# Graph attention over 8192 x 8192 edges: look-ahead masks, a ring of 5 in-place weight tiles, half of the edge codes on GpSimd, 12 of 64 blocks on ScalarE, tail groups of 6, 4 and 2 row tiles

**Profiler page.** The page is one execution under the profiler, slowest core; times in us unless marked ns, Lnnn a source line. Parts: engine busy times, 40 slices in busy tenths (PEclk is TensorE's granted clock), DMA queues, the critical chain, the costliest instruction groups (busy, mean ns, idle before and its releaser), DMA issues.

```text
span 1337.5 us, 21944 instructions
## 1 busy us (share of the span) xinstructions
PE 1100.6 (82%) x8724; PEld 445.4 (33%) x8766; DVE 1227.0 (92%) x1229; ACT 1146.5 (86%) x1073; POOL 142.7 (11%) x107
## 2 busy tenths in 40 slices
PE   2507677889888898989888998989888988999996
PEld 1402222333333333333333333333333333433331
DVE  6979999999999999999999999999999999988663
ACT  5859998999899998999899998999899998787663
POOL 0010000020000400041000400041000400030021
PEclk9858998999999999999999999999999999999998
DMA  9588886676665766666666766666666764341000
GB/s 252 192 303 295 296 301 227 226 248 229 219 233 210 252 233 221 222 236 234 217 241 206 252 222 219 228 233 241 220 230 216 243 225 152 126 142 64 1 13 4
DMA packets 55030, 278.25 MB, mean 208 GB/s; under 512 B 21136, under 2 KB 21136, under 8 KB 22160
## 3 DMA queue, kind: packets, MB, share of 16 engines
q1 hardware_dynamic: 53616, 272.66, 58.4%
q0 software_dynamic: 1312, 4.20, 1.0%
HBM read 274.74 MB, written 2.10 MB: 207 GB/s over the span
## 4 chain that ended last, share of the span: by engine, by line
ACT 37%; issue 22%; DVE 20%; PE 16%; DMA 4%; POOL 0%; DVEq 0%; ACTq 0%; another core or an unknown queue 0%; SPq 0%; POOLq 0%
ACT weights L356 20%; DVE expo L572 14%; ACT codes L342 10%; PE acc L754 8%; PE dens L766 5%; DMA adj_buf<-in_adj 3%; DVE dump L535 3%; PE masked_ps L738 3%; ACT masked_ps L365 3%; ACT codes L310 1%; DVE chunk_max L535 1%; ACT weights L352 1%; ACT s_rows L316 1%; ACT sumsT L377 1%; PE aux L707 0%
## 5 line engine op out<-in xcount | busy, mean ns | idle before, releaser
L356 ACT ACTIVATE weights<-expo,s_cols 128x1024 f32<-128x1024 f32 (+1 forms) x534 | 551.2, 1048 | 136.0 <-DVE expo L572 123.4
L572 DVE SCALAR_TENSOR_TENSOR expo<-u_rows,v_cols,masked_ps 128x1024 f32<-128x1024 f32 (+1 forms) x534 | 596.3, 1155 | 46.0 <-PE masked_ps L738 43.5
L535 DVE CUSTOM_DVE_ANT_0 dump<-s_rows,codes 128x2048 uint8<-128x2048 bf16 x256 | 590.9, 2308 | 37.6 <-ACT codes L342 37.0
L754 PE MATMUL acc<-weights,ent 128*64 128x512 f32 x2048 | 508.7, 612 | 85.9 <-ACT weights L356 70.5
L342 ACT ACTIVATE codes<-adj_buf 128x2048 fp8e4<-128x2048 int32 x256 | 485.4, 1897 | 18.4 <-DMA adj_buf<-in_adj 18.4
L738 PE MATMUL masked_ps<-shifts,codes 128*128 128x128 bf16 x4096 | 296.9, 221 | 86.0 <-ACT weights L352 39.9
L738 PEld LDWEIGHTS masked_ps<-shifts,codes 128*128 128x128 fp8e4 x4096 | 233.9, 98 | 316.5 <-DVE expo L572 176.3
L766 PE MATMUL dens<-weights,ones 128*32 128x512 f32 x2048 | 275.8, 611 | 0.0
L754 PEld LDWEIGHTS acc<-weights,ent 128*64 128x64 f32 x2048 | 122.6, 136 | 263.8 <-issue 143.2
L281 POOL TENSOR_TENSOR h_tile<-h_tile,full_sums 128x512 f32<-128x512 f32 (+1 forms) x9 | 21.1, 2349 | 939.9 <-DVE full_sums L610 939.9
L766 PEld LDWEIGHTS dens<-weights,ones 128*32 128x32 f32 x2048 | 40.5, 108 | 211.0 <-issue 211.0
(11 more groups left out here) (95 smaller groups left out, 296.3 us busy)
## 6 DMA issues: line engine op xcount, KB each, us to landing
adj_buf<-in_adj SPq DMA_DIRECT2D x256, 1024.0 KB, 4.7
ent<-in_L_gnn_entity_embs SPq DMA_DIRECT2D x4, 512.0 KB, 6.7
codes<-in_x SPq DMA_DIRECT2D x4, 512.0 KB, 8.5
x_tile<-in_x POOLq DMA_DIRECT2D x7, 256.0 KB, 5.9
out<-h_tile POOLq DMA_DIRECT2D x7, 256.0 KB, 6.0
x_tile<-in_x POOLq DMA_DIRECT2D x2, 128.0 KB, 4.2
out<-h_tile POOLq DMA_DIRECT2D x2, 128.0 KB, 3.3
a_sb<-in_L_gnn_a SPq DMA_DIRECT2D x2, 0.2 KB, 2.3
```

What stands on the lines that cost most here:

```text
L356: nc.scalar.activation(weights[:, n, cols], expo[:, dve_count[s] % NZ, 0:w], ACT.Exp, bias=s2_cols[:, j:j + 1]).then_inc(weights_ready, 1)
L535: dve.tensor_tensor_reduce(out=dump[:, :], in0=s2_rows[:, c * CH:(c + 1) * CH], in1=codes[:, code_slot(g, c), k, :].bitcast(U8), scale=1.0 ...
L572: dve.scalar_tensor_tensor(out=expo[:, dve_count[s] % NZ, 0:w], in0=u_rows[:, g % 2, 0:w], scalar=v_cols[:, j:j + 1], in1=masked_ps[:, s % ...
L754: pe.matmul(acc[odd * F:(odd + 1) * F, h * BANK:(h + 1) * BANK], ent[:, j + odd, 0:F], weights[:, n, cols.start + h * BANK:cols.start + (h ...
```

**Timings so far.**

| | before |
|---|---|
| time, median of 3 | 1339.74 us |
| the profiled execution: its own time / span | 1339.23 / 1337.5 us |
| VectorE busy | 1227.0 us (92%) |
| ScalarE busy | 1146.5 us (86%) |
| TensorE busy, matmuls | 1100.6 us (82%) |
| GpSimd busy | 142.7 us (11%) |
| DMA, mean | 208 GB/s, 278.25 MB |
| chain that ended last | ScalarE 37%, issue 22%, VectorE 20%, TensorE 16%, DMA 4% |

**Reference program.**

```python
h = maximum(layernorm(x), 0)                 # x: 8192 x 64, float32
Wh, We = h @ W, entity @ W                   # entity: 8192 x 64, W: 64 x 64
scores = (Wh @ a1)[:, None] + (We @ a2)[None, :]
e = where(scores > 0, scores, 0.2 * scores)
e = where(adj > 0, e, -9e15)                 # adj: 8192 x 8192, int32, 0 or 1, sparse
attention = softmax(e, axis=1)
out = x + elu(attention @ entity + h)
```

**Patch.** Five things change together. (1) The group sizes go from 4, 8 x 7, 4 to 4, 8 x 6, 6, 4, 2. (2) `ON_ACT` goes from 6 to 12 of 64 blocks, in groups of 8 tiles that are followed by a group of 8. (3) Codes of odd row tiles, from the second group on, are written by GpSimd as plain 0/1 bytes; the row constants are made per kind of tile (one more small VectorE instruction for each group). `adj_buf` holds 3 chunks, and ScalarE codes two chunks ahead. (4) VectorE writes its exponents straight into `weights`, a ring of 5, and Exp runs in place; `expo` and `sumsT` are gone. (5) TensorE's sums are split: the feature sums come first, then, where block s+3 is ScalarE's, the masks of s+4 and s+3, then the denominators; ScalarE takes its own Exp ahead of the neighbour's. Groups of up to 4 tiles rotate through four single PSUM banks. GpSimd's row work is cut into ten parts placed between its codes.

```diff
-    SIZES = [4] + [8] * 7 + [4]
+    SIZES = [4] + [8] * 6 + [6, 4, 2]
...
-    NA, NZ, NW = 2, 2, 4
+    NA, NW = 3, 5
+    AHEAD = 2
...
-    ON_ACT = (9, 19, 29, 39, 49, 59)
+    ON_ACT = tuple(2 * n + 1 for n in range(32) if n % 8 in (1, 3, 5))
...
         def on_act(s):
-            return s // NJ < NG - 2 and s % NJ in ON_ACT
+            g = s // NJ
+            return s % NJ in ON_ACT and SIZES[g] == GT and SIZES[g + 1] == GT
...
+        def mask_banks(s):
+            return [2 * (s % 2), 2 * (s % 2) + 1] if HALVES[s // NJ] == 2 else [s % 4]
+        def masks_by(s):
+            return s + 2 if on_act(s) else s if s > 0 and on_act(s - 1) else s + 1
+        def masks_ahead(s):
+            return min(s + 4 if s + 4 >= NS or HALVES[(s + 4) // NJ] == 2 else s + 6, NS)
...
+        def on_pool(q):
+            return chunks[q][0] > 0 and chunks[q][2] % 2 == 1
...
         def _(pool):
...
+            def make_code(q):
+                g, c, k = chunk_of(q)
+                pool.wait_ge(adj_here[q % NA], 16 * (q // NA + 1))
+                old = NC * g + c - RING
+                if old >= 0:
+                    pool.wait_ge(masked, JC * (old + 1))
...
+                pool.tensor_scalar(codes[:, code_slot(g, c), k, :].bitcast(U8), adj_buf[:, q % NA, :], 1.0, 0.0,
+                                   ALU.min, ALU.max).then_inc(pool_coded, 1)
...
+            for q in range(first_chunk[1], NQ):
+                pool.wait_ge(maxed, q - 1)
+                if on_pool(q):
+                    make_code(q)
...
         def _(act):
...
             for q in range(NQ):
-                if q + 1 < NQ:
-                    make_code(q + 1)
+                if q + AHEAD < NQ and not on_pool(q + AHEAD):
+                    make_code(q + AHEAD)
...
                 for s in range(steps_by(q - 1), steps_by(q)):
-                    make_weights(s)
+                    if on_act(s + 1):
+                        make_weights(s + 1)
+                    if not on_act(s):
+                        make_weights(s)
...
         def _(dve):
...
             def make_exponent(s):
...
-                dve.wait_ge(masked, s + 1)
+                dve.wait_ge(masked, masks_by(s))
...
-                if dve_count[s] >= NZ:
-                    dve.wait_ge(weights_ready, on_dve[dve_count[s] - NZ] + 1)
-                dve.scalar_tensor_tensor(out=expo[:, dve_count[s] % NZ, 0:w], in0=u_rows[:, g % 2, 0:w],
-                                         scalar=v_cols[:, j:j + 1], in1=masked_ps[:, s % 2, 0:w],
+                n, cols = weight_slot(s)
+                if last_user[s] is not None:
+                    dve.wait_ge(summed, summed_by[last_user[s]])
+                dve.scalar_tensor_tensor(out=weights[:, n, cols], in0=u_rows[:, g % 2, 0:w],
+                                         scalar=v_cols[:, j:j + 1], in1=mask_slot(s),
                                          op0=ALU.max, op1=ALU.add).then_inc(exponent_ready, 1)
...
         def _(pe):
...
-                for n in (s + 2, s + 3):
-                    if n < NS and on_act(n):
+                for n in range(begun, masks_ahead(s)):
+                    if on_act(n):
                         clear_step(n)
-                    elif n < NS:
+                    elif not on_act(n - 1):
                         mask_step(n)
-                sum_pair(s)
+                begun = max(begun, masks_ahead(s))
+                sum_features(s)
+                if s + 3 < NS and on_act(s + 3):
+                    mask_step(s + 4)
+                    mask_step(s + 3)
+                sum_dens(s)
```

More of the change, by code:

```diff
@@ L37, in graph_attention_kernel @@
     TINY = 1e-30
-    EDGE_BYTE, BARE_BYTE = 184.0, 56.0
-    SPREAD = 32.0
-    ON_ACT = (9, 19, 29, 39, 49, 59)
+    MINUS_BYTE = 184.0
+    UNIT = 2.0 ** -9
+    SPREAD = 0.25
+    ON_ACT = tuple(2 * n + 1 for n in range(32) if n % 8 in (1, 3, 5))
     PARTS = 4
@@ L93, in graph_attention_kernel @@
         code_max = sb("code_max", [P, GT])
+        edge_byte = sb("edge_byte", [P, GT + 4])
+        edge_sign = sb("edge_sign", [P, GT + 4])
+        row_gap = sb("row_gap", [P, GT])
         row_max = sb("row_max", [P, GT])
@@ L154, in graph_attention_kernel @@
         S2_STEPS = 2 * PARTS + 2
-        ROW_STEPS = 6
-        HALVES = [n // FT for n in SIZES]
+        ROW_STEPS = 7
+        HALVES = [-(-n // FT) for n in SIZES]
         ROUNDS = [h + 1 for h in HALVES]
@@ L176, in width, with half, half_tiles @@
             return SIZES[g] * P
+        def half(g, h):
+            return slice(h * BANK, min((h + 1) * BANK, width(g)))
+        def half_tiles(g, h):
+            return range(h * FT, min((h + 1) * FT, SIZES[g]))
         def weight_slot(s):
@@ L188, in graph_attention_kernel @@
             n, cols = weight_slot(s)
-            spots = [(n, b) for b in range(cols.start // BANK, cols.stop // BANK)]
+            spots = [(n, b) for b in range(cols.start // BANK, -(-cols.stop // BANK))]
             last_user.append(max([users[b] for b in spots if b in users], default=None))
@@ L205, in graph_attention_kernel, with mask_slot, await_code @@
         act_steps = [s for s in range(NS) if on_act(s)]
+        def mask_banks(s):
+            return [2 * (s % 2), 2 * (s % 2) + 1] if HALVES[s // NJ] == 2 else [s % 4]
+        def mask_slot(s):
+            return masked_ps[:, mask_banks(s)[0] * BANK:mask_banks(s)[0] * BANK + width(s // NJ)]
+        def masks_by(s):
+            return s + 2 if on_act(s) else s if s > 0 and on_act(s - 1) else s + 1
+        def masks_ahead(s):
+            return min(s + 4 if s + 4 >= NS or HALVES[(s + 4) // NJ] == 2 else s + 6, NS)
+        bank_users, users = [], {}
+        for s in range(NS):
+            bank_users.append(set(users[b] for b in mask_banks(s) if b in users))
+            for b in mask_banks(s):
+                users[b] = s
+        def on_pool(q):
+            return chunks[q][0] > 0 and chunks[q][2] % 2 == 1
+        pool_chunks = [q for q in range(NQ) if on_pool(q)]
+        act_chunks = [q for q in range(NQ) if not on_pool(q)]
+        def await_code(engine, q):
+            if on_pool(q):
+                engine.wait_ge(pool_coded, pool_chunks.index(q) + 1)
+            else:
+                engine.wait_ge(act_coded, act_chunks.index(q) + 1)
         def chunk_of(q):
@@ L235, in _ @@
                 if q >= NA:
-                    sp.wait_ge(coded, q - NA + 1)
+                    await_code(sp, q - NA)
                 sp.dma_start(adj_buf[:, q % NA, :],
@@ L247, in _ @@
             pool.memset(ones[:, :], 1.0).then_inc(ones_ready, 1)
+            pool.memset(edge_byte[:, :], MINUS_BYTE).then_inc(edges_ready, 1)
+            pool.memset(edge_sign[:, :], 1.0).then_inc(edges_ready, 1)
+            pool.wait_ge(edges_ready, 2)
+            for k in range(1, GT, 2):
+                pool.memset(edge_byte[:, k:k + 1], 1.0).then_inc(edges_ready, 1)
+                pool.memset(edge_sign[:, k:k + 1], -1.0 / UNIT).then_inc(edges_ready, 1)
             def wide(ap, g):
@@ L251, in wide, with load_rows, finish @@
                     "p (t o) -> p t o", o=1).to_broadcast([P, SIZES[g], F])
-            pool.wait_ge(ent_sum_copied, 1)
-            pool.wait_ge(ln_step, 5)
-            for g in range(NG):
+            def make_code(q):
[4 more added lines that the diff above has]
+                    pool.wait_ge(masked, JC * (old + 1))
+                else:
+                    pool.wait_ge(ln_step, 5)
+                pool.tensor_scalar(codes[:, code_slot(g, c), k, :].bitcast(U8), adj_buf[:, q % NA, :], 1.0, 0.0,
+                                   ALU.min, ALU.max).then_inc(pool_coded, 1)
+            def load_rows(g):
+                rows = slice(first_tile[g] * P, first_tile[g + 1] * P)
+                if g > 0:
+                    pool.wait_ge(res_step, 3 * g)
+                pool.dma_start(x_tile[:, 0:SIZES[g], :],
+                               x[rows, :].rearrange("(t p) f -> p t f", p=P)).then_inc(x_here, 16)
+            def finish(g, part):
                 n = SIZES[g]
@@ L258, in _ @@
                 h, neg, xs = h_tile[:, 0:n, :], neg_tile[:, 0:n, :], x_tile[:, 0:n, :]
[L259 to L287, removed]
@@ L297, in _ @@
-                pool.wait_ge(out_step, g + 1)
-                pool.dma_start(out[rows, :].rearrange("(t p) f -> p t f", p=P),
-                               h).then_inc(stored, 16)
+                if part == 0:
+                    if g == 0:
+                        pool.wait_ge(ent_sum_copied, 1)
+                        pool.wait_ge(ln_step, 5)
+                    pool.wait_ge(row_step, ROW_STEPS * (g + 1))
+                    if g > 0:
+                        pool.wait_ge(turn_taken, first_round[g])
+                    pool.tensor_tensor(bare_sums[:, 0:n, :],
+                                       ent_sum[:, :].rearrange("p (o f) -> p o f", o=1).to_broadcast([P, n, FA]),
```

(126 more changed lines are left out.)

68 lines of the change are left out of this document (33 added, 35 removed).

**Predicted.** The prediction took VectorE to bound the middle groups, busy 151.1 of 155 us. From 1339.7 us it took 30 for five groups, added 4.5 for the first and took 5 for the tail: about 1309 us, range 1282 to 1342.

**Outcome.** Slower: a run takes 2.0% more time than it did.

The change made the kernel slower: 1366.76 us (median of 4, 1365.62 to 1369.02) against 1339.05 us in the same runs, a ratio of 1.0203 (95% interval 1.0188 to 1.0218).

What follows compares the result with a forecast made beforehand.

Steps and rivals of the forecast that it cites:

- the sum: Whole kernel: 1339.7 - 30 (five middle groups) + 4.5 (first group) - 5 (tail), about 1309 us.
- GpSimd's row: Profile row of GpSimd's 128 x 512 clamp, 0.71 us undisturbed, 2.0 us on average elsewhere; basis for sizing its codes.
- 155 us each: Length taken for each of six groups of 8 tiles in a row before the change, bounded by VectorE.
- The forecast of 149 us for the changed group: Middle group of 8: 7.7 us of exponents leave VectorE, TensorE comes to some 139 us, group settles near 149 us.
- the five groups that were to save 30 us: Middle groups of 8 that keep ScalarE's blocks: 6 us saved in each, 30 us together.
- 400 us where the same stretch took 405: Tail: last 8 tiles about 152 us, then 6, 4, 2 about 115, 80, 42, and closing 12 us.
- The 4.5 us that the first group was to lose: First group of 4: loses its six blocks on ScalarE, giving about 4.5 us back.
- VectorE's relief: Groups of 8 with ScalarE's blocks: 6 exponents of 1.277 us leave VectorE, 7.7 us, and one small instruction is added.
- The strongest way to end slower: GpSimd's codes take 9 us beside VectorE's maximum, filling 164 us of each group; VectorE waits; time near 1385 us.

**Why the prediction was wrong.**

The forecast was 1309 us, faster by 31; measured was 1366.8, slower by 28.

**The main cause** is two losses that the sum did not hold. GpSimd's new code writing holds up VectorE, the engine that bounds the kernel: with those codes taken away only for the first group of 8 and for row tile 1 of every group, the kernel took 1342.0 us, 24.8 less, and VectorE's busy time fell by 24.5 us. And the new group sizes cost 18.3 us: with the sizes 4, 8 x 7, 4 put back alone it took 1348.5 us. With both undone it took 1324.2 us, 15 us less than before the change.

**What failed first: GpSimd's row was read in one direction.** From clamps of 128 x 512 that took 0.71 us in one place and 2.0 us in another, the forecast took it that VectorE slows GpSimd, sized a code at 5 to 7 us, and asked only if it fits. The code took 1.89 us and fitted; what it costs is VectorE's, a term that the sum put at nothing. A maximum that starts while it runs took 2.94 us where 2.28 is usual, 15 of 32 beside the first group of 4 (82.9 us there, 73.9 before); the small row subtraction took 1.8 us where it takes 0.17. Instructions with one operand in PSUM were not held (the 1024-wide exponent 1.276 us, 1.277 before).
The trace of the kernel before had the warning: in a middle group one maximum of 32 took 3.04 us, the others 2.28 or 2.29, and that one starts inside a product of GpSimd:

```profile
441.86 1.28 POOL L292 TENSOR_TENSOR h_tile<-h_tile,neg_tile 128x512 f32<-128x512 f32 x1
442.25 3.04 DVE L535 CUSTOM_DVE_ANT_0 dump<-s_rows,codes 128x2048 uint8<-128x2048 bf16 x1
```

The Trainium skill, "SBUF — State Buffer", section "SBUF: two separate sides", says that VectorE and GpSimd share one pair of ports as an exclusive lock, against a VectorE instruction with two SBUF inputs when GpSimd's reads SBUF, and the one that starts second blocks. The trace agrees for the maximum and for the subtraction.

**The base was mis-sized.** "155 us each" for a middle group was the length of the windows that the rows were taken over, and not of a group. By the starts of the groups' shifts it was 150 us. The forecast of 149 us for the changed group was near (150.2 on average), but 5 of the 6 us saved in each group were saved from a time that had never been there. Even with both losses undone, the five groups that were to save 30 us took 743.3 us in place of 746.7, 3.4 less; these 27 us, less some 12 that came out better than forecast elsewhere, are the 15 us by which that run stayed above 1309. It was the same with the last stretch: "400 us where the same stretch took 405" ended at 395.9, but had been 382.3. That 400 came near is luck: the last group of 8 was put at 152 us and took 143.6, the last 2 tiles with the closing were put at 54 and took 60.9. The 4.5 us that the first group was to lose with its six blocks on ScalarE did not show: without GpSimd's codes beside it, it took 112.7 us, 114.2 before.

**VectorE's relief was right, and TensorE took it back.** In a middle group 6 more exponents left VectorE, and its wait for codes (3.6 us) went. In their place came 8.1 us of waits for masks. TensorE had 136 us of work in 150 (132 before), with two clears for each block, and waited for ScalarE besides; with 11 us of its sums left out the wait fell to 2.7 us and the group to 146.9 us. With 6 blocks in place of 12 the time was 1373.7 us: the doubling paid, but 7 us in all and not the 38 us of exponents (30 times 1.277) that it moved.

**The tail.** Every group runs 64 steps, and their fixed costs do not shrink with the width: an exponent of 512 columns takes 0.74 us, one of 256 still 0.48. Sizes of 6, 4 and 2 make 192 steps where 8 and 4 made 128. With 8 and 4 put back, TensorE was busy for 205.1 us in the last 12 tiles in place of 229.0, and they took 225.0 us in place of 252.2. The group of 8 ahead of them was 8.4 us longer there, with 32 chunks beside it in place of 24, but also with 12 blocks on ScalarE that the new sizes take from it. So the 18.3 us are the price of the sizes as a whole; what the missing blocks have in it was not tried apart. With the old sizes the last 4 tiles took 95.4 us, 103.1 before; that this comes from the four rotating banks was not shown alone.

**The strongest way to end slower** was put at codes of 9 us, with VectorE waiting for them. It was the right engine and the wrong mechanism: VectorE waited for codes for 5 us in the whole run, less than the 37 of before.

**What to carry to other kernels.**

Before work goes to a helper engine, ask what its instruction does to the bottleneck's while it runs, not only whether it fits; a hold shows as a longer instruction, not as idle time, so compare the mean duration of the same instruction with and without the helper beside it.
A stage's length is the distance between two marks of the program, never the width of the window that its rows were taken over.
When an engine at 97% is relieved and another stands at 90% behind it, count the gain up to that other engine's waits, and count fixed costs per step before making a tail of more and narrower groups.

**What had not been expected of the hardware.**

A VectorE subtraction of 128 x 8 took 1.80 us behind a GpSimd clamp of 1.89 us that had begun 0.11 us earlier, and a maximum over two SBUF operands 2.94 us in place of 2.28. A scaling of 128 x 6, one tile by a column of scalars, was held too: once it took 1.00 us where 0.23 is usual, beside a GpSimd product of 1.06 us that had begun 0.08 us earlier. GpSimd's clamp of 128 x 2048 from int32 to bytes took 1.892 us, close to ScalarE's 1.897 for the same tile. The Trainium skill, "GPSIMD Engine Reference", section "Engine selection", has GpSimd at roughly line rate for elementwise work with one input, and at about half VectorE's speed with two. For two inputs the trace agrees: a sum of 128 x 512 took GpSimd 1.28 us, a product of that size VectorE 0.69. For one input no run here has both engines do the same tile; GpSimd's clamp took 0.92 ns an element (1892 ns over 2048).
